# GNN attention with residual layer norm: one gathered tile in 96 is fetched row by row from two other queues

### What is the reference?

```python
Q_h, K_h, V_h = ((x @ W + b).reshape(N, 8, 12) for W, b in (q, k, v))
E     = (edge_attr @ We + be).reshape(-1, 8, 12)
score = K_h[src] * Q_h[dst] / sqrt(12) * E
score = exp(clip(score.sum(-1, keepdims=True), -5.0, 5.0))
wV    = segment_sum(V_h[src] * score, dst)
Z     = segment_sum(score, dst)
out   = layernorm(x + (wV / (Z + 1e-6)).reshape(N, 96))
```

### What was edited?

The hardware loop now covers 24 groups (96 tiles) per turn and has 15 turns. The last tile of the last group of each turn is not gathered by POOL. Its 128 rows are loaded by 128 direct DMAs of one row (768 bytes) each: SP issues 63 of them, three in each of the steps 2 to 22 of the turn, and ACT issues 65, two in step 1 and three in each of the steps 2 to 22. The node numbers are read from an SBUF row into registers, up to three at once, and each one is the address of a DMA. The group concerned has a buffer of its own, `kv_far`; POOL gathers its other three tiles into it. The rows may be issued once the messages of the previous far group are made, and DVE waits for all of them before it multiplies K of that group.

```diff
+BODY = 2 * KV_SLOTS
+BODIES = LOOP_END // 2
+FAR_TILE = GROUP_TILES - 1
+SP_ROWS = [3 if 2 <= k < BODY - 1 else 0 for k in range(BODY)]
+ACT_ROWS = [3 if 2 <= k < BODY - 1 else 2 if k == 1 else 0 for k in range(BODY)]
...
+        kv_far = sb("kv_far", [P, GROUP_TILES, 2 * DIM])
+        far_src_sb = sb("far_src_sb", [1, (BODIES - 1) * P], int32)
...
+        def wait_far_rows(eng, p, i, u, half):
+
+            if not isinstance(i, int) and is_far(i, u, half):
+                uses = p * (BODIES - 1) + body_of[eng]
+                eng.wait_ge(far_rows_sp, 16 * sum(SP_ROWS) * uses)
+                eng.wait_ge(far_rows_act, 16 * sum(ACT_ROWS) * uses)
+
+        def load_rows(eng, rows, p, i, u, half, first_row):
+
+            k = KV_SLOTS * half + u
+            if not rows[k]:
+                return
+            body = body_of[eng]
+            if sum(rows[:k]) == 0:
+                eng.wait_ge(msg_ready, p * GROUPS + BODY * body)
+            first = first_row + sum(rows[:k])
+            _, values = nc.values_load_multi_w_load_instructions(
+                far_src_sb[0:1, bass.ds(P * body + (first - P), rows[k])], engines=[eng.engine],
+                min_val=0, max_val=NODES - 1,
...
+            for n, value in enumerate(values):
+                row = first + n
+                yield kv_far[row:row + 1, FAR_TILE, :].rearrange("p (a b) -> p a b", a=2), \
+                    kv_table[bass.ds(value, 1), :].rearrange("p (a b) -> p a b", a=2)
...
+            with eng.Fori(1, BODIES) as body:
+                body_of[eng] = body
+                for half in range(2):
+                    for u in range(KV_SLOTS):
+                        step(2 * body + half, u, half)
...
# SP, at the end of each step
+                    if half is not None:
+                        for to, row in load_rows(sp, SP_ROWS, p, i, u, half, 0):
+                            sp.dma_start(to, row).then_inc(far_rows_sp, 16)
...
# POOL
+                with pool.Fori(1, BODIES) as body:
+                    for k in range(BODY):
+                        pool.wait_ge(msg_ready, p * GROUPS + BODY * body + (k - KV_SLOTS + 1))
+                        if k == BODY - 1:
+                            gather(k, FAR_TILE, kv_far, far_gathered)
+                        else:
+                            gather(k, GROUP_TILES, kv[k % KV_SLOTS], kv_ready[k % KV_SLOTS])
...
# DVE, ahead of the product with K
+                            wait_gathered(dve, i, u, half)
+                            wait_far_rows(dve, p, i, u, half)
...
# ACT, at the end of each step
+                        wait_gathered(act, i, u, half)
                         copy_indices(u, KV_SLOTS * i + (u + KV_SLOTS))
+                    if half is not None:
+                        for to, row in load_rows(act, ACT_ROWS, p, i, u, half, sum(SP_ROWS)):
+                            act.dma_start(to, row).then_inc(far_rows_act, 16)
```

More of the change, by code:

```diff
@@ L25 @@
 LOOP_END = GROUPS // KV_SLOTS - 1
+BODY = 2 * KV_SLOTS
+BODIES = LOOP_END // 2
 KV_SLOT_GROUPS = [len(range(s, GROUPS, KV_SLOTS)) - (s < X_GROUPS) for s in range(KV_SLOTS)]
-POOL_FIRST = X_GROUPS + KV_SLOTS
-POOL_LOOP = (GROUPS - POOL_FIRST) // KV_SLOTS
+KV_SLOT_GROUPS[KV_SLOTS - 1] = len(range(KV_SLOTS - 1, GROUPS, BODY))
+FAR_TILE = GROUP_TILES - 1
+SP_ROWS = [3 if 2 <= k < BODY - 1 else 0 for k in range(BODY)]
+ACT_ROWS = [3 if 2 <= k < BODY - 1 else 2 if k == 1 else 0 for k in range(BODY)]
+FAR_GATHERED = 64 + 16 * FAR_TILE * (BODIES - 1)
 NODE_TILES = 50
@@ L50, with gnn_resnorm @@
 SCALE = HEAD_DIM ** -0.5
+assert LOOP_START == 2 and LOOP_END % 2 == 0 and sum(SP_ROWS) + sum(ACT_ROWS) == P
 assert TILES % GROUP_TILES == 0 and NODES % NODE_TILES == 0 and LAST_WINDOW + WINDOW <= NODES_PAD
 assert PIECES * PIECE + REST_PARTITIONS * PIECE_TILES == NODES and PIECES == GROUPS // KV_SLOTS - 1
-def gnn_resnorm(nc, x_tiles, x_nodes, edge_tiles, src, dst, first_dst, weights, out):
+def gnn_resnorm(nc, x_tiles, x_nodes, edge_tiles, src, far_src, dst, first_dst, weights, out):
     fp32 = mybir.dt.float32
@@ L208, in gnn_resnorm @@
         kv_ready = [sem(f"kv_ready{s}") for s in range(KV_SLOTS)]
+        far_gathered = sem("far_gathered")
+        far_src_ready = sem("far_src_ready")
+        far_rows_sp = sem("far_rows_sp")
+        far_rows_act = sem("far_rows_act")
         edge_ready = [sem(f"edge_ready{s}") for s in range(SLOTS)]
@@ L263, in slot_uses, with is_far @@
             return p * SLOT_GROUPS[slot(u, k)] + i * (KV_SLOTS // SLOTS) + ((u + k) // SLOTS + 1)
[L265 to L271, removed]
-        def all_groups(eng, step, first, last):
[L275 to L281, removed]
+        def is_far(i, u, half, k=0):
+            if isinstance(i, int):
+                return (KV_SLOTS * i + u + k) % BODY == BODY - 1
+            return (KV_SLOTS * half + u + k) % BODY == BODY - 1
@@ new lines, in kv_of, with wait_gathered @@
+        def kv_of(i, u, half, k=0):
+            if is_far(i, u, half, k):
+                return kv_far
+            if isinstance(i, int) and 0 <= KV_SLOTS * i + u + k < X_GROUPS:
+                return x_kv[u + k]
+            return kv[(u + k) % KV_SLOTS]
+        def wait_gathered(eng, i, u, half):
+            if is_far(i, u, half):
+                eng.wait_ge(far_gathered, 64 + 16 * FAR_TILE * (i // 2 if isinstance(i, int) else body_of[eng]))
+            elif u == KV_SLOTS - 1:
+                eng.wait_ge(kv_ready[u], 64 * (i // 2 + 1 if isinstance(i, int) else body_of[eng] + 1))
+            else:
+                eng.wait_ge(kv_ready[u], 64 * (i + (1 if u >= X_GROUPS else 0)))
@@ new lines, in wait_far_rows @@
+        def wait_far_rows(eng, p, i, u, half):
[14 more added lines that the diff above has]
+                min_val=0, max_val=NODES - 1,
+                skip_runtime_bounds_check_because="an index of a node, as those that GpSimd gathers by")
+            for n, value in enumerate(values):
+                row = first + n
+                yield kv_far[row:row + 1, FAR_TILE, :].rearrange("p (a b) -> p a b", a=2), \
+                    kv_table[bass.ds(value, 1), :].rearrange("p (a b) -> p a b", a=2)
@@ new lines, in gnn_resnorm @@
+        body_of = {}
+        def all_groups(eng, step, first, last):
+            for g in range(first, BODY):
+                step(g // KV_SLOTS, g % KV_SLOTS, None)
+            with eng.Fori(1, BODIES) as body:
[3 more added lines that the diff above has]
+                        step(2 * body + half, u, half)
+            for g in range(BODY * BODIES, last + 1):
+                step(g // KV_SLOTS, g % KV_SLOTS, None)
@@ L343, in _ @@
                          ).then_inc(rest_residual_ready, 16)
+            sp.dma_start(far_src_sb[:, :], far_src).then_inc(far_src_ready, 16)
             sp.sem_inc(out_written, 16)
@@ L349, in _ @@
                 sp.wait_ge(q_written[h], 16 * len(range(h, CHUNKS, Q_BUFS)))
+            for h in range(2):
+                sp.wait_ge(kv_written[h], 16 * (CHUNKS // 2))
             sp.wait_ge(constants_ready, 1)
+            sp.wait_ge(far_src_ready, 16)
             with sp.Fori(0, passes) as p:
@@ L359, in store_piece, with step @@
                                  ).then_inc(out_written, 16)
-                def step(i, u):
+                def step(i, u, half):
                     if has_piece(i) and u == 0:
@@ L434, in _, with gather @@
             with pool.Fori(0, passes) as p:
-                def gather(s):
+                def gather(g, tiles, buffer, gathered):
                     pool.wait_ge(idx_ready, group_count)
                     pool.reg_add(group_count, group_count, 1)
-                    for j in range(GROUP_TILES):
+                    for j in range(tiles):
                         nc.gpsimd.indirect_dma_start(
-                            out=kv[s][:, j, :], out_offset=None, in_=kv_table,
-                            in_offset=bass.IndirectOffsetOnAxis(ap=idx[s][:, j:j + 1], axis=0),
-                        ).then_inc(kv_ready[s], 16)
@@ L444, in _ @@
[L444 to L452, removed]
+                            out=buffer[:, j, :], out_offset=None, in_=kv_table,
@@ new lines, in gather, with gather_group @@
+                            in_offset=bass.IndirectOffsetOnAxis(ap=idx[g % KV_SLOTS][:, j:j + 1], axis=0),
+                        ).then_inc(gathered, 16)
+                def gather_group(g):
+                    if g >= X_GROUPS + KV_SLOTS:
+                        pool.wait_ge(msg_ready, p * GROUPS + (g - KV_SLOTS + 1))
+                    if g % BODY == BODY - 1:
+                        gather(g, GROUP_TILES, kv_far, far_gathered)
+                    else:
+                        gather(g, GROUP_TILES, kv[g % KV_SLOTS], kv_ready[g % KV_SLOTS])
@@ new lines, in _ @@
+                for g in range(X_GROUPS, BODY):
+                    gather_group(g)
+                with pool.Fori(1, BODIES) as body:
[3 more added lines that the diff above has]
```

(38 more changed lines are left out.)

### What does the profiler show before the change?

The page is one execution under the profiler, slowest core; times in us unless marked ns, Lnnn a source line. Parts: engine busy times, 40 slices in busy tenths (PEclk is TensorE's granted clock), DMA queues, the critical chain, the costliest instruction groups (busy, mean ns, idle before and its releaser), DMA issues.

```text
span 2053.4 us, 41667 instructions
## 1 busy us (share of the span) xinstructions
PE 1797.7 (88%) x8326; PEld 1578.3 (77%) x8326; DVE 1193.0 (58%) x3301; ACT 437.7 (21%) x1772; POOL 1535.9 (75%) x1621
## 2 busy tenths in 40 slices
PE   7599999889888888888888888888888888889886
PEld 5499999777777777777777777777777777777775
DVE  5666666555555555555555555555555555555555
ACT  3311222122222212222211222221222222122222
POOL 6777777777777777777777777777777777777775
PEclk9855555555555555555555555555555555555555
DMA  6655555555555455555455554545555545555553
GB/s 219 185 154 143 149 146 145 134 138 135 134 133 136 135 133 135 137 135 133 134 136 133 138 134 135 135 132 137 135 137 135 135 132 133 137 136 134 136 133 83
DMA packets 210711, 284.30 MB, mean 138 GB/s; under 512 B 59083, under 2 KB 142422, under 8 KB 210678
## 3 DMA queue, kind: packets, MB, share of 16 engines
q0 software_dynamic: 76864, 157.00, 28.8%
q1 hardware_dynamic: 133814, 126.94, 22.5%
HBM read 272.70 MB, written 11.00 MB: 138 GB/s over the span
## 4 chain that ended last, share of the span: by engine, by line
POOL 45%; issue 18%; PE 12%; DMA 11%; DVE 9%; DVEq 3%; POOLq 1%; ACT 1%; SPq 0%; ACTq 0%
POOL kv L439 45%; DMA kv<-kv_table,idx 11%; PE banks L898 5%; PE banks L928 3%; PE banks L916 2%; DVE score L678 2%; DVE msg L630 2%; DVEq L669 2%; DVE prod L648 2%; PE banks L836 1%; DVE hot_bf L608 1%; PE banks L856 1%; DVE prod L663 1%; DVE acc L673 0%; POOLq L437 0%
## 5 line engine op out<-in xcount | busy, mean ns | idle before, releaser
L439 POOL DMA_INDIRECT kv<-kv_table,idx x1580 | 1503.1, 951 | 491.2 <-issue 422.4
L898 PE MATMUL banks<-w_all,edge 97*128 97x96 f32 x3224 | 797.2, 428 | 156.3 <-DVE prod L663 150.0
L898 PEld LDWEIGHTS banks<-w_all,edge 97*128 97x128 f32 x3224 | 719.3, 327 | 186.9 <-issue 162.0
L928 PEld LDWEIGHTS banks<-hot,msg 128*104 128x104 f32 x3224 | 650.0, 292 | 96.6 <-issue 69.0
L928 PE MATMUL banks<-hot,msg 128*104 128x32 f32 x3224 | 594.3, 348 | 7.2 <-DVE msg L630 6.4
L648 DVE TENSOR_TENSOR prod<-kv,banks 128x384 f32<-128x384 f32 x395 | 218.1, 552 | 552.2 <-DMA kv<-kv_table,idx 550.0
L916 PE MATMUL banks<-q_diag,hot_t 128*128 128x384 bf16 x1209 | 466.7, 524 | 3.2 <-ACT hot_t L796 1.7
L807 ACT ACTIVATE msg<-clipped 128x32 f32<-128x32 f32 x403 | 92.5, 229 | 1040.7 <-DVE clipped L692 997.3
L630 DVE TENSOR_TENSOR msg<-kv,msg 128x384 f32<-128x384 f32 x395 | 217.8, 551 | 36.4 <-ACT msg L807 34.7
L663 DVE TENSOR_TENSOR prod<-prod,banks 128x384 f32<-128x384 f32 x403 | 221.6, 550 | 10.6
L916 PEld LDWEIGHTS banks<-q_diag,hot_t 128*128 128x128 bf16 x1209 | 159.9, 148 | 80.1 <-issue 73.0
(11 more groups left out here) (88 smaller groups left out, 395.6 us busy)
## 6 DMA issues: line engine op xcount, KB each, us to landing
edge<-in_edge_tiles SPq DMA_DIRECT2D x403, 192.0 KB
q_diag<-q_table SPq DMA_DIRECT2D x1612, 18.0 KB
kv<-kv_table,idx POOLq DMA_INDIRECT x1580
kv_table<-kv_stage SPq DMA_DIRECT2D x10, 480.0 KB, 3.6
q_table<-q_parts SPq DMA_DIRECT2D x10, 360.0 KB, 2.5
x_buf<-in_x_tiles SPq DMA_DIRECT2D x10, 240.0 KB, 3.6
x_res<-in_x_nodes SPq DMA_DIRECT2D x32, 71.2 KB
out_nodes<-normed SPq DMA_DIRECT2D x32, 71.2 KB
```

The costliest lines, as they stand in the source:

```text
L439: nc.gpsimd.indirect_dma_start(out=kv[s][:, j, :], out_offset=None, in_=kv_table, in_offset=bass.IndirectOffsetOnAxis(ap=idx[s][:, j:j + 1 ...
L898: last = nc.tensor.matmul(e_ps[b1][:, j * DIM:(j + 1) * DIM], edge[s1][:, j * TILE:(j + 1) * TILE], w_edge, start=True, stop=True)
L928: last = nc.tensor.matmul(sum_ps[b1], msg[b1][:, j, :], hot[slot(u, -1)][:, j, :], start=(j == 0), stop=(j == GROUP_TILES - 1))
```

### What were the times without the change?

| what | before |
|---|---|
| median of 3 runs | 2056.7 us (2054.01 to 2058.96) |
| the profiled execution, its own time | 2055.3 us |
| the profiled execution, span in the trace | 2053.4 us |
| PE busy | 1797.7 us (88%) |
| POOL busy | 1535.9 us (75%) |
| DVE busy | 1193.0 us (58%) |
| ACT busy | 437.7 us (21%) |
| granted TensorE clock from the second twentieth on | 0.5 of full speed |
| DMA engines busy, most of the span | 0.4 to 0.6 |

### What happened to the run time?

New time over old: 1.089, so slower.

The changed kernel takes 2238.97 us (2238.51 to 2240.13), against 2056.7 us before: a ratio of 1.089, with a 95% interval of 1.0877 to 1.0903. It is slower by 182 us, where 17 us less were forecast.

What follows compares the result with a forecast made beforehand. GpSimd's gathers were taken to bound the loop at 1.25 us each: 15 fewer save 18.8 us, 2056.7 - 18.8 = 2038, plus 2 us for losses from late rows gives 2040 us, with a range of 2034 to 2062 us.

Steps and rivals of the forecast that it cites:

- GpSimd bounds the loop, and 15 gathers less are worth 18.8 us: Main loop: GpSimd's gathers set the pace, so each of 15 gathers it doesn't make saves 1.25 us, 18.8 us in all.
- Three rows cost SyncE 2.1 us: SyncE's step: three row loads add 0.84 us of register reading plus 3 x 0.43 us of issuing, about 2.1 us.
- SyncE's step is 2.9 us of work, 5.0 with rows, and 116 us in a turn fit under 118.6: SyncE's turn: 21 x 5.0 + 3 x 2.9 plus 2.4 us for node pieces, 116 us, barely fits GpSimd's 118.6 us.
- The way to a slower kernel: SyncE: values read singly or slow row issues make its step 5.3 us, a turn 122.4, the time 2096 us; slower: 0.2.
- Rows land one or two us late, and that delays only VectorE: Step 22's rows may land one or two us after GpSimd's three tiles, delaying only VectorE; 2 us added for such losses.
- ScalarE has room for the rows: ScalarE idles 3.5 us ahead of its exponential, so it can take the 2.1 us of three row loads.

### Why was the prediction wrong?

**The cause of the measured time.** The SyncE queue became the engine that sets the pace. It issues an edge load and four Q windows for each group, and now three single rows as well. A step with rows takes it 5.44 us, against 5.0 us of GpSimd's four gathers, and a turn of 24 groups takes 131.7 us, against 120.4 us before. From 320 to 2150 us its queue waits for nobody, where in the kernel before it waited 439.3 us for TensorE. (131.7 - 120.4) x 15 turns = 170 of the 182 us. The rest lies at the ends: in the kernel before, the first three turns of 12 groups took only 50 us each on VectorE and not 60, and with SyncE in front they don't; 7.6 us more pass before the loop and 21.4 us less behind it. With SyncE's rows and the wait for them left out and ScalarE's kept, the kernel took 0.9935 of the time before; with ScalarE's left out and SyncE's kept, 1.081. With all rows issued but both queues reading three numbers only once a turn (a step of 4.36 us) it took 0.9939. With the same 128 rows, two a step on SyncE (4.83 us) and four on ScalarE, it took 0.9984.

**GpSimd bounds the loop, and 15 gathers less are worth 18.8 us: the mechanism was right, the size a little high.** With ScalarE's rows alone the kernel was 13.7 us faster than the kernel before on the same chip (2051.59 against 2065.27 us; by the ratio's interval, 10 to 17 us). The traces were not taken side by side (2055.3 us before; 2044.17 us here, the fastest of four executions). In them all gathers and the gaps before them sum to 1983.6 us, against 1994.3 before: 10.7 us less, and the span is 11.1 us shorter. The rest of the 18.8 us there: a gather took 954 ns and not 951 (4.3 us over 1565 gathers), and the idle time ahead of the gathers was 490.5 us where 15 gathers at 0.31 us less give 486.5 (4.0 us), about as much as one wait of 4.1 us for a free buffer, where the longest before was 0.3 us.

**Three rows cost SyncE 2.1 us: right in sum, with some luck.** The read and its surroundings take 0.97 us where 0.84 were put down, and the three issues 1.10 where 3 x 0.43 were: together 2.07 us, as the two misses nearly cancel.

**SyncE's step is 2.9 us of work, 5.0 with rows, and 116 us in a turn fit under 118.6: this step failed.** The 2.9 us were taken from the start of the edge load to the end of the fourth Q window. The registers, waits and branches between that end and the next edge load were missing: 0.33 us, and a step without rows takes 3.20 us when nothing holds it up. The read of the window's start also became slower, by 0.17 us (0.27 to 0.44), as soon as SyncE issued rows, with or without ScalarE's. The kernel before could have told: there too it took 0.43 us or more in all 63 steps in which the DMA ahead of the edge load was that of a node piece and not a Q window. 2.9 + 0.33 + 0.17 + 2.07 = 5.5 us, and 5.44 were measured. On a margin of 2.6 us in a turn, 21 times 0.44 us more decides everything.

**A second term was not in the sum at all: the jump back to the head of the loop.** Twice as many groups in the body made the loop's code longer. SyncE then stood still for 2.4 to 2.9 us at each jump, and VectorE for 2.7 to 3.2 us; in the kernel before it was 0.2 us on both. The load of the next node piece came 3.2 us after the last Q window of a turn; before it came 0.9 us after it, as in these lines of the kernel before (start us, us, what):

```profile
852.33 1.71 SPq L385 DMA_DIRECT2D q_diag<-q_table  x4
854.95 0.30 SPq L368 DMA_DIRECT2D x_res<-in_x_nodes  x1
```

That is about 2.3 us x 15 = 35 us of the 182, an estimate. GpSimd's body, also of 24 groups, shows no such pause. The packets of the instruction queue q14 rose from 22 to 299 over the run; the first fence is that line of the kernel before, the second of the changed one (packets, MB, share of 16 engines), and the third the chain on VectorE in the changed kernel, where L331 is the loop:

```profile
q14 instruction: 22, 0.18, 0.0%
```

```profile
q14 instruction: 299, 2.45, 0.4%
```

```profile
966.94 0.05 DVE clipped L768
966.99 0.03 issue
967.03 0.06 DVEq L331
967.09 3.04 issue
970.12 0.19 DVEq L331
```

The Trainium skill, "Runtime: NRT & Kernel Launch", section "Instruction fetch mechanics", says that a taken branch whose target lies outside the current two pages of the instruction memory makes the engine fetch the page before it goes on. The pause and the packets agree with that. For ScalarE a run shows that the length of its own code decides: with its rows left out, its loop still covered 24 groups and its jump took 0.2 us instead of 2.7, with 209 recorded instructions in a turn against 449. SyncE without its rows still had 448 of them, and paused 2.6 us. No run here had SyncE's rows in a loop of the old length, so for SyncE and VectorE the cause of the pause is read from the traces before and after (225 and 250 instructions, then 680 and 501), not shown by a run. TensorE jumped without a pause with 644.

**The way to a slower kernel named SyncE's step, with chance 0.2, and put it at 2096 us.** That was the right queue and the right path. It was put down to values read one by one or to slow issues of rows, though, and neither happened. Its turn of 122.4 us left out the jump (2.3 us more than before), took the steps without rows as 2.9 and not 3.2 us, and had a step of 5.3 us, where 5.44 was the common one and 5.56 the mean.

**Rows land one or two us late, and that delays only VectorE: the consequence was right, the size was not.** VectorE waited 12 us for them once a turn. Yet with the rows sent to a buffer that nobody reads, the ratio to before stayed at 1.089, and with two rows a step on SyncE and four on ScalarE VectorE still waited 10 us once a turn (150.7 us in all) in a kernel as fast as before. Those waits, and GpSimd's of 13 us after them, are read as the way in which the engines fall back to SyncE's pace.

**ScalarE has room for the rows: right.** Its 65 rows alone left the kernel faster than before, and with 86 of them, and 42 on SyncE, it was no slower.

### What carries over to other kernels?

The cost of an issuing queue is the distance from one step's first instruction to the next one's in a stretch where the queue waits for nothing, not the sum of the issues that a timeline lists; registers, waits and the loop's branch belong to it. When work moves from the bounding engine to a queue that is "idle", sum the queue's whole turn and give it a margin, since a few tenths of a microsecond come back in each step. A large wait that equals the loss (here 182 us of VectorE for the far rows) needs a run that takes it away before it is called the cause.

### What did the runs show of the hardware?

- Register reads from SBUF on SyncE took 0.27 us for one value (before), 0.47 for two, 0.67 for three, and 0.30 for four, in the median. On ScalarE the medians were 0.67 us for two, 0.88 for three and 0.49 for four. The Trainium skill, "Runtime: NRT & Kernel Launch", section "Instruction fetch mechanics", gives about 200 ns for each register even in bulk; one to three values on SyncE agree with it, four at once don't: there the measurement decides.
- The Trainium skill, "DMA: Bandwidth & Descriptors", section "Latency and other measured facts", gives about 600 ns as the floor of such a read; the 0.27 us of the kernel before are less than half of it, and the measurement decides.
- A DMA of one row from an address in a register takes SyncE 0.23 us to issue and 0.41 us from one to the next, registers included; a Q window of 32 rows 0.37 and 0.43 us. The edge load took 0.32 us to issue, with 192 KB against 18 KB for a Q window and 0.8 KB for a row: the size does not set the time on the issuing side.
- The read of the window's start on SyncE took 0.26 to 0.30 us in every step in which a Q window was the DMA ahead of the edge load, and 0.43 us or more where it was a row or a node piece, in the kernel before and in all others, also where the row numbers were read once a turn. Why the DMA before it matters was not found.
- A jump back to the loop's head took at most 0.3 us on SyncE, VectorE, ScalarE and GpSimd where the engine's turn had up to 250 recorded instructions, and 2.4 to 3.7 us on SyncE, VectorE and ScalarE where it had 345 or more.
